# Cross-attention and expert layer on one core: the program rewritten in beats, two expert slots behind each run of scores

**Profiler page.** How to read it: one execution, slowest core, us unless ns; L and a number is a source line. 1 busy time by engine, 2 the same in 40 slices (tenths; PEclk the granted TensorE clock), 3 DMA queues, 4 the chain that set the end, 5 groups by cost and what they waited for, 6 DMA issues and landing times.

```text
span 321.1 us, 5940 instructions
## 1 busy us (share of the span) xinstructions
PE 287.8 (90%) x2130; PEld 198.3 (62%) x2130; DVE 208.9 (65%) x550; ACT 175.3 (55%) x404; POOL 150.1 (47%) x259
## 2 busy tenths in 40 slices
PE   2287989989899999999999999999999999986795
PEld 1154554445366677667777677767766676765794
DVE  4739463555756886887688759866897445355452
ACT  3252054445646774677577756866655665534442
POOL 5456012511303736374536554664443353545774
PEclk9999999999758999999999999999999999999999
DMA  6742011210231015101510251033002100400300
GB/s 172 300 159 74 2 36 35 70 35 1 97 130 41 2 38 197 53 0 51 185 53 1 75 161 51 2 99 143 13 3 92 62 2 1 133 16 0 135 17 16
DMA packets 14557, 22.10 MB, mean 69 GB/s; under 512 B 2424, under 2 KB 11840, under 8 KB 14272
## 3 DMA queue, kind: packets, MB, share of 16 engines
q1 hardware_dynamic: 12096, 13.27, 12.8%
q10 hardware_dynamic: 2432, 8.46, 8.0%
HBM read 13.00 MB, written 1.11 MB: 44 GB/s over the span
## 4 chain that ended last, share of the span: by engine, by line
PE 73%; DVE 12%; ACT 5%; issue 3%; POOL 3%; DMA 2%; POOLq 0%; DVEq 0%
PE s_bank L944 14%; PE y_bank L887 14%; PE turn_bank L877 13%; PE o_bank L906 11%; PE misc L787 6%; DVE negm L690 5%; PE misc L834 4%; PE misc L840 2%; DVE g_t L630 2%; PE turn_bank L950 2%; PE misc L815 2%; PE y_bank L960 1%; ACT g_hi L508 1%; POOL g_lo L449 1%; PE y_bank L923 1%
## 5 line engine op out<-in xcount | busy, mean ns | idle before, releaser
L449 POOL TENSOR_TENSOR g_lo<-g_t,g_hi 128x256 fp32r<-128x256 f32 x128 | 93.1, 734 | 109.1 <-ACT g_hi L508 109.1
L530 ACT ACTIVATE probs<-s_bank 128x512 f32<-128x512 f32 x128 | 74.9, 597 | 62.3 <-PE s_bank L944 62.0
L690 DVE TENSOR_REDUCE negm<-turn_bank 128x2 f32<-128x512 f32 x128 | 86.3, 688 | 34.3 <-PE turn_bank L950 34.2
L630 DVE SCALAR_TENSOR_TENSOR g_t<-turn_bank,b_neg,cw_b 128x256 f32<-128x256 f32 x128 | 61.1, 480 | 48.8 <-PE turn_bank L877 45.9
L508 ACT ACTIVATE g_hi<-g_t 128x256 fp32r<-128x256 f32 x128 | 52.6, 412 | 34.7 <-DVE g_t L630 34.6
L950 PE MATMUL turn_bank<-Ks,Qs 32*128 32x256 f32 x256 | 69.8, 378 | 0.4 <-DVE negm L690 0.4
L944 PE MATMUL s_bank<-Qs,Ks 32*128 32x256 f32 x256 | 66.8, 358 | 0.5 <-ACT probs L530 0.5
L944 PEld LDWEIGHTS s_bank<-Qs,Ks 32*128 32x128 f32 x256 | 41.8, 211 | 25.9 <-issue 8.8
L906 PE MATMUL o_bank<-probs,v_pad 128*32 128x256 f32 x512 | 47.2, 445 | 1.4 <-ACT probs L530 1.4
L950 PEld LDWEIGHTS turn_bank<-Ks,Qs 32*128 32x128 f32 x256 | 44.6, 226 | 4.6 <-DVE negm L690 2.8
L887 PE MATMUL y_bank<-g_hi,w_lo 128*128 128x256 f32 x128 | 44.5, 348 | 0.4 <-issue 0.2
(11 more groups left out here) (107 smaller groups left out, 338.8 us busy)
## 6 DMA issues: line engine op xcount, KB each, us to landing
cw_b<-cw_scratch ACTq DMA_DIRECT2D x8, 768.0 KB, 5.5
cw_b<-in_L_ffn_W_dram SPq DMA_DIRECT2D x2, 1024.0 KB, 7.7
Qs<-q_hi SPq DMA_DIRECT2D x16, 128.0 KB, 2.1
Ks<-k_hi SPq DMA_DIRECT2D x16, 128.0 KB, 2.3
cw_b<-cw_scratch ACTq DMA_DIRECT2D x8, 256.0 KB, 3.9
c_cur<-in_ctx_dram SPq DMA_DIRECT2D x8, 128.0 KB, 2.4
Qs<-zero_rows SPq DMA_DIRECT2D x8, 128.0 KB, 2.5
Qs<-q_lo SPq DMA_DIRECT2D x8, 128.0 KB, 2.1
```

The source lines that it names most:

```text
L449: pool.tensor_tensor(g_lo[:, n % G_BUFS, :], g_t[:, n % G_BUFS, :], g_hi[:, n % G_BUFS, :].bitcast(F32), ALU.subtract).then_inc(g_lo_ready, 1)
L530: act.activation(probs[:, s % P_BUFS, :, :], s_bank[s % 2][:, :, :], ACT.Exp, scale=EXP_SCALE).then_inc(p_ready, 1)
L630: dve.scalar_tensor_tensor(g_t[:, n % G_BUFS, :], hidden_bank(n, m.live()), b1_neg[:, n:n + 1], cw_b[:, b.par, n // 2, :], op0=ALU.max, op ...
L690: dve.tensor_reduce(negm[:, m.par, :, maxima_head(s)], scores_bank(s, dd.live()), AX.X, ALU.max, negate=True)\
```

**Old kernel.**

| | before |
|---|---|
| median of 3 runs | 323.33 us (322.88 to 324.38) |
| profiled execution, own time | 322.89 us |
| profiled execution, span | 321.1 us |
| TensorE busy | 287.8 us (90%) |
| VectorE busy | 208.9 us (65%) |
| ScalarE busy | 175.3 us (55%) |
| GpSimd busy | 150.1 us (47%) |
| TensorE's share of the chain that ended last | 73% |

**Task.**

```python
x = x + mha(layernorm(x), ctx, ctx)        # softmax(Q K^T / sqrt(8)) V, then Wo; all with biases
n = layernorm(x)
probs = softmax(n @ Wr + br); top_p, top_i = top_k(probs, 2)
cw = sum(one_hot(top_i, 8) * top_p[..., None], axis=-2)
h = relu(einsum('bsh,ehd->bsed', n, W1) + b1)
y = einsum('bsed,edh->bseh', h, W2) + b2
out = x + einsum('bseh,bse->bsh', y, cw)
```

**Patch.** The steps of 16 slots become beats of four heads, four beats to a batch. Each stage has a beat at which it begins, counted from the first maxima of its batch; each engine's program is one loop over the beats. TensorE issues the scores of two heads of B and two of M together, then two expert slots, then values and small products, and then the same again. The half of the heads that a batch begins with alternates with the batch's parity, so that B's and M's heads lie in different halves of the array's rows. The order of the uses of the three turn banks is listed once. Buffers of the gated product go from four to eight, the split of the expert weights is cut into quarters, the routing chain and the layout of the padded V are rearranged, and matmuls on the identity whose results nobody reads are added while no experts run.

```diff
-G_BUFS = 4
-W2_LAG = 4
-SLOTS = 16
-AHEAD = 3
-LAG_A, LAG_M, LAG_B, LAG_C, LAG_D = 0, 1, 2, 3, 4
+G_BUFS = 8
+BEATS = 4
+QUAD = 4
+TURNS = 3
+STATS, IN_T, PROJECT, STACK, LOAD_CTX = -6, -5, -3, -3, -5
+MAXIMA, SHIFTS, SCORES, VALUES, V_AT = 0, (2, 4), 4, 5, 2
+HEADS, CONTEXT, RESIDUAL, X2_T, ROUTER, RANKED, COMBINED = 8, 9, 9, 10, 11, 12, 12
+HIDDEN, DOWN, BIAS2, OUT = 13, 14, 15, 18
+FIRST_BEAT, LAST_BEAT = STATS, BEATS * (B - 1) + OUT
+SPLITS, SPLIT_HI_FROM, SPLIT_LO_FROM = 4, 0, 3
+BUSY_START, BUSY_BEAT = 16, 4
...
+def group_of(b, half):
+    return half ^ b.par
+def head_of(b, n):
+    half, j, c = n // HG, n // 4 % 2, (0, 2, 1, 3)[n % 4]
+    return group_of(b, half) * HG + c * 2 + j
-def maxima_head(s):
-    return s // HG * HG + s // 2 % 4 + 4 * (1 - s % 2)
+def maxima_head(b, s):
+    return group_of(b, s // HG) * HG + s // 2 % 4 + 4 * (s % 2)
+def turn_order():
+    order = []
+    for t in range(FIRST_BEAT, LAST_BEAT + 1):
+        (m, q), (h, hq) = during(t, MAXIMA), during(t, HIDDEN)
+        for pair in ((0, 1), (2, 3)):
+            if m:
+                order += [("maxima", H * m.n + QUAD * q + k) for k in pair]
+            if h:
+                order += [("hidden", TILES * h.n + QUAD * hq + k) for k in pair]
+    return order
...
+            def keep_busy(bank, times):
+                for _ in range(times):
+                    pe.matmul(bank, ident[:, :], ident[:, :], start=True, stop=True)
+            def turn_taken(use):
+                if turn_of[use] >= TURNS:
+                    kind, n = order[turn_of[use] - TURNS]
+                    pe.wait_ge(negm_ready if kind == "maxima" else g_ready, n + 1)
...
+            def experts(h, hq, d, dq, ks):
+                for k in ks:
+                    if h:
+                        hidden(h, QUAD * hq + k)
+                    if d:
+                        down(d, QUAD * dq + k)
...
+            def scores(n, m, s):
+                if s:
+                    if n % HG == 0:
+                        pe.wait_ge(shifts_in[n // HG], 16 * (s.n + 1))
+                    if H * s.n + n >= 2:
+                        pe.wait_ge(p_ready, H * s.n + n)
+                if m:
+                    if n == 0:
+                        pe.wait_ge(stacked[m.buf], 16 * stack_dmas(m))
+                    for h in (n, n + 1):
+                        turn_taken(("maxima", H * m.n + h))
+                for t in range(NT):
+                    for h in (n, n + 1):
+                        if s:
+                            quad, rows = tile_of(head_of(s, h))
+                            last_s = pe.matmul(s_bank[h % 2][:, t, :], Ks[s.buf][rows, quad, t * P:(t + 1) * P],
+                                               Qs[s.buf][rows, quad, :], start=True, stop=True)
+                            if t == NT - 1 and h == n + 1:
+                                last_s.then_inc(s_ready, 1)
+                        if m:
+                            quad, rows = tile_of(maxima_head(m, h))
+                            last_m = pe.matmul(scores_bank(m, h)[:, t, :], Qs[m.buf][rows, quad, t * P:(t + 1) * P],
+                                               Ks[m.buf][rows, quad, :], start=True, stop=True)
+                            if t == NT - 1 and h == n + 1:
+                                last_m.then_inc(m_ready, 1)
...
+            keep_busy(y_bank[:, S:S + P], BUSY_START)
...
+            for t in beats:
+                m, q = during(t, MAXIMA)
+                s, _ = during(t, SCORES)
+                scores(QUAD * q, m, s)
+                h, hq = during(t, HIDDEN)
+                d, dq = during(t, DOWN)
+                b = at(t, OUT)
+                if b:
+                    out_transposes(b)
+                experts(h, hq, d, dq, range(0, QUAD // 2))
+                v, vq = during(t, VALUES)
+                if v:
+                    values(v, vq)
...
+                if m or s:
+                    scores(QUAD * q + 2, m, s)
...
+                if not h and not d:
+                    if t == BIAS_SUM:
+                        bias_sum()
+                    elif t < VALUES:
+                        keep_busy(o_bank[:, 0, 0:P], BUSY_BEAT)
+                    elif t == VALUES:
+                        pe.wait_ge(bias2_ready, 1)
+                    if t >= VALUES and t < HIDDEN:
+                        keep_busy(y_bank[:, S:S + P], BUSY_BEAT)
+                experts(h, hq, d, dq, range(QUAD // 2, QUAD))
...
```

More of the change, by code:

```diff
@@ L60, in __init__, with at, during @@
         self.buf = n % QK_BUFS
[L62 to L66, removed]
     def rows(self):
         return slice(NT * self.n, NT * self.n + NT)
+def at(t, beat):
+    n, over = divmod(t - beat, BEATS)
+    return Batch(n) if over == 0 and 0 <= n < B else None
+def during(t, beat):
+    n, q = divmod(t - beat, BEATS)
+    return (Batch(n) if 0 <= n < B else None), q
 def stack_dmas(b):
     return STACK_DMAS * (b.n // QK_BUFS + 1)
[L78 to L99, removed]
+def group_of(b, half):
[3 more added lines that the diff above has]
+    return group_of(b, half) * HG + c * 2 + j
 def tile_of(h):
@@ L229, in xattn_moe @@
         o_bank = ps("o_bank", [P, 2, S])
-        turn_banks = [ps(f"turn_bank{n}", [P, 512]) for n in range(3)]
+        turn_banks = [ps(f"turn_bank{n}", [P, 512]) for n in range(TURNS)]
         y_bank = ps("y_bank", [P, 512])
@@ L322, in xattn_moe, with hidden_bank, scores_bank @@
         block = es.enter_context(nc.Block())
[L327 to L333, removed]
+        beats = range(FIRST_BEAT, LAST_BEAT + 1)
+        order = turn_order()
+        turn_of = {use: turn for turn, use in enumerate(order)}
+        def hidden_bank(b, n):
+            return turn_banks[turn_of["hidden", TILES * b.n + n] % TURNS][:, 0:S]
+        def scores_bank(b, h):
+            turn = turn_of["maxima", H * b.n + h]
+            return turn_banks[turn % TURNS][:, :].rearrange("p (t s) -> p t s", t=NT)
         @block.sync
@@ L374, in stack, with shift @@
                       .then_inc(stacked[b.buf], 16)
-            def shift(b, g):
-                sp.wait_ge(shift_ready[g], b.n + 1)
+            def shift(b, half):
+                g = group_of(b, half)
+                sp.wait_ge(shift_ready[half], b.n + 1)
                 sp.dma_start(Qs[b.buf][64 * g + 3:64 * g + 64:16, :, :].bitcast(F32),
[L380 to L397, removed]
+                             shift_rows[:, half, :].bitcast(F32)).then_inc(shifts_in[half], 16)
+            for t in beats:
+                for half in range(2):
+                    b = at(t, SHIFTS[half])
+                    if b:
+                        shift(b, half)
+                b = at(t, LOAD_CTX)
+                if b and b.n >= 2:
+                    sp.dma_start(c_cur[:, b.par, :, :], ctx_in[:, b.rows(), :]).then_inc(c_loaded, 16)
+                b = at(t, STACK)
+                if b:
+                    stack(b)
+                b = at(t, OUT)
+                if b:
+                    sp.wait_ge(out_ready, b.n + 2)
+                    sp.dma_start(out[:, b.rows(), :], x_all[:, b.rows(), :]).then_inc(stored, 16)
             sp.wait_ge(stored, 16 * B)
@@ L429, in inverse_root, with spread_b1, weights_low @@
                     .then_inc(nmr_ready[ln], 1)
[L431 to L439, removed]
+            def spread_b1():
+                pool.wait_ge(w2_loaded, 16 * LOADS_W2)
+                pool.wait_ge(const_ready, 2)
+                for e in range(E):
+                    last = pool.tensor_copy(b1_cols[:, 2 * e:2 * e + 2, e], b1_in[:, 2 * e:2 * e + 2])
+                last.then_inc(b1_cols_ready, 1)
+            def weights_low(k):
+                if k == SPLITS:
                     pool.wait_ge(setup_bias2, 1)
-                w_lo, w_in, w_hi = ((w1_lo, w1_in, w1_hi), (w2_lo, w2_in, w2_hi))[k]
+                rows = slice(k % SPLITS * TILES // SPLITS, (k % SPLITS + 1) * TILES // SPLITS)
+                w_lo, w_in, w_hi = ((w1_lo, w1_in, w1_hi), (w2_lo, w2_in, w2_hi))[k // SPLITS]
                 pool.wait_ge(w_hi_ready, k + 1)
-                pool.tensor_tensor(w_lo[:, :, :], w_in, w_hi[:, :, :].bitcast(F32), ALU.subtract)\
+                pool.tensor_tensor(w_lo[:, rows, :], w_in[:, rows, :], w_hi[:, rows, :].bitcast(F32), ALU.subtract)\
                     .then_inc(w_lo_ready, 1)
@@ L450, in second_part @@
                                    g_hi[:, n % G_BUFS, :].bitcast(F32), ALU.subtract).then_inc(g_lo_ready, 1)
[L452 to L491, removed]
@@ L493, in _ @@
-            pool.wait_ge(const_ready, 1)
-            steps(one_step)
+            pool.wait_ge(const_ready, 1)
+            for t in beats:
+                b = at(t, X2_T)
+                if b:
+                    inverse_root(b, 1)
+                b = at(t, IN_T)
+                if b:
+                    if b.n == 1:
+                        pool.wait_ge(xn_ready, NT)
+                    inverse_root(b, 0)
+                    if b.n == 0:
```

(271 more changed lines are left out.)

507 lines of the change are left out of this document (143 added, 364 removed).

**Forecast.** With all stages live, TensorE's order of work was taken to bound the kernel. From 323 us, 16 for full beats and 10 for the fill came off and 4 for the deeper schedule went on: 301 us, range 287 to 318.

**Effect.** Run time went up by 0.75%.

The rewritten kernel took 324.65 us (median of 10 runs, 323.79 to 326.16) beside 322.69 us for the kernel before (319.67 to 325.02): a ratio of 1.0075, 95% interval 1.0041 to 1.0108. Forecast were 301 us. Single executions of one kernel lie up to 2% apart, so a difference of one or two us is read from the interval. The profiled execution took 323.79 us with a span of 321.8 us.

The account below looks back on a forecast made before the run.

Parts of the forecast that it names:

- TensorE's own work: Full beats: score matmuls in four row groups, 0.42 x 4 falling to about 1.1 us, and fewer switches: 1.0 us saved.
- The full beat of 6.8 us: All stages live: a beat (a quarter of a batch) falls from 7.5 to 6.8 us.
- VectorE's sum of 6.0 us: All stages live: VectorE needs 6.0 us of each 7.5 us beat.
- the coupling: Full beats: VectorE's 6.0 us and three shared banks tying its order to TensorE's give back some of the 1.0 us.
- the expected 16 us: Full stretch: the gain from beats of 6.8 us over some 23 full beats.
- The fill: First 76 us: fillers may bring the faster pace; with the split weights cut, 0.8 us from each of twelve beats, 10 us.
- The deeper schedule: Whole kernel: a schedule two to three beats deeper adds about 4 us.
- The strongest way to the other side: No further row-group overlap, TensorE waits on VectorE's reductions, 7.7 us beats, slow fill, deeper schedule: 330 us; slower given 0.13.

**Why the prediction was wrong.**

**The main cause of the measured outcome.** The rewritten program took work from TensorE but made it wait at fixed places in each batch, for engines with time to spare (VectorE was busy 69% of a full beat) whose written order put other work first. Two such places account for 19.4 us: with both removed the kernel took 305.21 us instead of 324.65, and the stretch with all stages live fell from 181.8 to 165.8 us. The first is VectorE's routing block of some 2.1 us, which stands in one piece ahead of the reductions that free the shared PSUM banks; with it cut short alone the kernel took 311.37 us, and TensorE's wait for those reductions fell from 4.8 to 0.5 us in three batches. That run left work out and also sent the experts' weights off earlier (3.1 us of its gain lie in the tail), so what another order alone would give isn't shown. The second is the first down block of a batch, which waits for GpSimd (it forms the remainders of Q and K first) and for VectorE (it reduces two maxima before it empties the result bank). With both moved the kernel took 315.15 us; with GpSimd's block moved alone 323.57, not told apart from no change; VectorE's addition wasn't moved alone. With these waits left in, the fill gave 7.4 us and the full stretch 1.9, and a longer tail took 10.0 back.

**TensorE's own work: right.** The prediction said that four score matmuls in four row groups would overlap and that fewer switches between full and 32-row matmuls would help. A run with two heads of each stage costs 0.42 us, what one head cost before, and with all stages live TensorE's busy time fell from 180.7 us in 24 beats to 155.6 in 23: by 0.8 us a beat, where 1.0 was expected. The Trainium skill, "TensorE: Matmul & The Clock Gate", Part 3: Packing small matmuls, says that small matmuls placed in different tiles of the array run concurrently; the trace agrees, with those 0.42 us.

**The full beat of 6.8 us: the step that failed.** The prediction took TensorE's saving, found VectorE's sum of 6.0 us below it, and let 0.3 us go for the coupling (7.5 - 1.0 is 6.5). The beat measured 8.3 us in the middle of the kernel and 7.9 over the whole stretch, against 7.5 and 7.7 before, so that the expected 16 us became 1.9, and those only because the stretch is some one beat shorter. With the waits above removed a beat took 7.2 us (165.8 in 23 beats). A sum of busy time below the beat says that an engine has room, not that its results come in time. Before, VectorE's work was spread over the sixteen slots of a step, its routing over several of them, and TensorE waited 1.8 us in four batches. The rewritten order gives VectorE its work in larger pieces, and with three shared banks and runs that need two, a delay of 2 us reached TensorE as a wait of 1.36 us within half a beat. The places could be read from the written order of the engines; the prediction didn't lay those side by side.

With the score matmuls put back into two row groups alone the kernel took 333.33 us, 8.7 us more, for 17.5 us of added TensorE work in the profiled execution. So the path was neither TensorE's alone nor free of it.

**The fill: right in kind, a little too much.** The prediction gave 10 us to fillers and a better fill; the first hidden block came 7.4 us earlier. The faster pace came: eight value matmuls took 1.08 us in the fill before, and in the rewritten kernel, from 48 us on, sixteen took 1.07. Without the matmuls on the identity the kernel took 332.43 us (four runs, 327.78 to 334.07), so they are worth 3 to 9 us, and without them the rewrite would have lost some 2 to 4% to the kernel before.

**The deeper schedule: mis-sized.** It was put at 4 us. From the last exponential to the end the kernel took 42.9 us before and 52.9 after, 10 us more. Two things are seen there: the tail holds 37 hidden blocks instead of 32, and VectorE waits 7.3 us in it for the broadcast of the experts' weights, where it waited 1.8 before. How the 10 us divide between them was not tested.

**The strongest way to the other side** was told in part: it had TensorE waiting on VectorE's reductions and a full beat of 7.7 us. It tied that to row groups that don't overlap and to a slow fill, neither of which came, and so to 330 us; with overlap and a faster fill the same waits gave 324.65.

**What to carry to other kernels.**

When a change makes the bounding engine faster, the next question is who hands it each buffer and what stands in that engine's written order ahead of the handing over; a lower sum of busy time doesn't answer it. A wait may have two releasers that end together: taking GpSimd's away measured nothing (323.57 us beside 324.65), both 9.5 us. Where a new schedule is deeper, its tail is to be costed with the latencies that the full stretch hides.

**What the runs showed of the hardware.**

A wait of TensorE can cost more than its length. In the run with GpSimd's block moved alone, TensorE waited 1.39 us for a down block, and for the next 3.3 us the granted clock was 0.50, the lower of its two levels (1.2 GHz). Windows of that run ahead of the wait's end and behind it (the third column from the end is the granted clock):

```profile
122.00:126.30 4.30, 2.69 (x26) 2.16 (x24) 3.68 (x11) 3.04 (x9) 2.70 (x4) 1.00 0.28 93
126.60:129.90 3.30, 3.30 (x25) 2.10 (x24) 0.51 (x2) 0.83 (x2) 3.04 (x7) 0.50 0.32 106
```

In the rewritten kernel, in and behind an early wait of 7.5 us (for the second batch's normalised input, which ScalarE finished just ahead of the wait's end), it was 0.50 from 18 to 35 us. The Trainium skill, "TensorE: Matmul & The Clock Gate", Part 1, says that "the default state is throttled, and activity releases the throttle"; the trace agrees, with the clock at 0.50 behind both waits. Not every wait does this: behind one of 1.37 us for a down block of the rewritten kernel, which ended at 163.65 us, the clock stayed at 1.00.

The clock column is not to be trusted early in a span. In the kernel before it stands at 1.00 from 60 to 80 us, while eight value matmuls took 1.08 us there:

```profile
60.00:80.00 20.00, 18.59 (x106) 10.48 (x106) 10.60 (x27) 9.62 (x20) 2.95 (x9) 1.00 0.06 15
61.22 1.08 PE L906 MATMUL o_bank<-probs,v_pad 128*32 128x256 f32 x8
```

They took the same 1.08 us at 89.22 us, where the column reads 0.50, and 0.64 at 107.20, where it reads 1.00. So the durations show the pace of the fill, the column doesn't, and the mean clocks of the two kernels' whole spans (0.978 before, 0.936 after) can't be compared.
